# Gathers issued ahead of their sums, and reordered norms, rows and turns around an attention

## The edit

The gathers get a list of their own: five are issued before the first sum, and behind every sum gathers are issued until they stand five ahead of the sums (two ahead in the last quarter of the feed-forward that an attention follows). In the second attention the norm units stand at other places, for the first chunk up to a job later; the rows of the third and fourth groups of tiles are made by VectorE in place of ScalarE, those of the third group ahead, during the down projection; and a turn of the output is held until a projection job has issued its first piece. In the opening, the rows of a group and their turns are interleaved, and the last group's rows follow the third group's turns.

```diff
--- before.py
+++ after.py
@@ -655,13 +655,21 @@
                 vg = [[(f, False) for f in v_group(c, g)] for g in range(NQA)]
                 nu = [(norm_unit(c, q), False) for q in range(NQA)]
                 bu = [(b_, False) for b_ in bias_units(c)]
+
                 for qc in range(NQA):
                     for m in range(2):
                         p = [(f, False) for f in proj_units(c, m, qc)]
-                        u += p[:3] + ([nu[qc - 1]] if m == 0 and qc else []) + p[3:]
+                        if m == 0 and c and qc:
+                            n_ = 1 if qc < 3 else 3
+                            p.insert(n_, nu[qc - 1])
+                        elif m == 0 and qc > 1:
+                            p.insert(1 if qc == 2 else 3, nu[0 if qc == 2 else 2])
+                        u += p
                     if qc < 2:
                         u += vg[qc]
-                u += vg[2][:2] + [nu[3], vg[2][2], bu[0], vg[2][3], bu[1]] + vg[3][:2] + [bu[2]] + vg[3][2:]
+                    elif qc == 2:
+                        u += vg[2][:1] + ([] if c else [nu[1]]) + vg[2][1:]
+                u += vg[3][:2] + [nu[3], vg[3][2], bu[0], vg[3][3], bu[1], bu[2]]
                 return u, []
             for qc in range(NQA):
                 for m in range(2):
@@ -828,7 +836,7 @@
         uq, uv = chunk_units(0)
         ready = 0
         for n_, p in enumerate(uq):
-            g = sum(n_ >= m for m in ((8, 17, 26) if a else (12, 25, 34)))
+            g = sum(n_ >= m for m in ((8, 17, 26) if a else (12, 24, 37)))
             if n_ == 0:
                 start = [k.takepr(b) for b in range(8)]
                 pfree.update({6: start[6], 7: start[7]})
@@ -844,6 +852,7 @@
             f()
         uq, uv = [], []
         nv = 0
+        late = []
         for j in range(len(steps) + LAG + 4):
             c, i = j // per, j % per
             now[0] = j
@@ -867,8 +876,10 @@
             if j == per * (CC - 1) + LAG + 1:
                 for jj in range(6):
                     pre["loadwo"](jj, [sfree[CC - 2], pvfree[CC - 2]])
-            for f in soon.pop(j, []):
-                f()
+            late += soon.pop(j, [])
+            if a or not uq:
+                while late:
+                    late.pop(0)()
             if j >= len(steps):
                 continue
             if a:
@@ -885,7 +896,11 @@
                     uv.pop(0)()
             else:
                 while uq and (55 - len(uq)) * 15 < 55 * (i + 1):
+                    was = pj["open"]
                     uq.pop(0)[0]()
+                    if pj["open"] and not was:
+                        while late:
+                            late.pop(0)()
             if i == per - 1:
                 assert not uq and not uv, (len(uq), len(uv))
         now[0] = None
@@ -1373,31 +1388,43 @@
 
         cg_free = [None] * 6
         comb = []
-        nth = [0]
-
-        def combine(t, kk):
+
+        ahead = []
+        slot_tok = []
+
+        def gather(n):
             def go():
-                i = nth[0] % 6 if nth[0] < 54 or not nxt else 2 * (nth[0] % 3) + 1
-                nth[0] += 1
-                col = 4 * t + kk
+                i = n % 6 if n < 54 or not nxt else 2 * (n % 3) + 1
                 tg = k.op("g", lambda e: e.indirect_dma_start(
-                    f["cg"][i][:], None, ys, bass.IndirectOffsetOnAxis(f["sli"][:, col:col + 1], 0)),
+                    f["cg"][i][:], None, ys, bass.IndirectOffsetOnAxis(f["sli"][:, n:n + 1], 0)),
                     waits=gone + [cg_free[i]], inc=f"cg{i}", n=16)
+                slot_tok.append((i, tg))
+            return go
+
+        def combine(n):
+            def go():
+                t = n // 4
+                i, tg = slot_tok[n]
                 xa = sb["x"][:, t * H:(t + 1) * H]
                 xt[t] = k.op("v", lambda e: e.scalar_tensor_tensor(
-                    xa, f["cg"][i][:], f["w4"][:, col:col + 1], xa, ALU.mult, ALU.add),
+                    xa, f["cg"][i][:], f["w4"][:, n:n + 1], xa, ALU.mult, ALU.add),
                     waits=[tg, xt[t]], inc="vec")
                 cg_free[i] = xt[t]
                 part(t)
             return go
-        for t in range(NT):
-            for kk in range(4):
-                comb.append(combine(t, kk))
+        for n in range(4 * NT):
+            ahead.append(gather(n))
+            comb.append(combine(n))
 
         def run_comb(n):
             for _ in range(n):
                 if comb:
                     comb.pop(0)()
+
+                done = 4 * NT - len(comb)
+                deep = 5 if done < 48 or not nxt else 2
+                while ahead and len(slot_tok) < done + deep:
+                    ahead.pop(0)()
 
         def group(g, last):
             if nxt and not last:
@@ -1419,9 +1446,14 @@
                 group(1, False)
             if n == 6:
                 group(1, True)
+            if n == 12 and nxt:
+                for t in quad[0]:
+                    nxt.norm(t)
             if n == 11 and pre:
                 for m in range(3):
                     pre["loadw"](m, 0, [hh_free[0]])
+        for _ in range(5):
+            ahead.pop(0)()
         ubanks += [2, 3]
         for n, u in enumerate(units):
             u()
@@ -1453,15 +1485,21 @@
     casts = cast_pieces()
     ncast = len(casts)
 
+    def rows_a(g, turns):
+
+        for t in range(4 * g, 4 * g + 4):
+            ln.norm_s(t)
+            if turns and t > 4 * g:
+                ln.turn(t - 1)
+        if turns:
+            ln.turn(4 * g + 3)
+
     def stats_a(g):
         for t in range(4 * g, 4 * g + 4):
             ln.stats(t)
             if g and t == 4 * g:
                 ln.shift(g - 1)
-                for u in range(4 * g - 4, 4 * g):
-                    ln.norm_s(u)
-                    if g == 1:
-                        ln.turn(u)
+                rows_a(g - 1, g == 1)
         ln.rstd(g)
 
     def lead_a(g):
@@ -1472,16 +1510,16 @@
             for t in range(4, 8):
                 ln.turn(t)
             stats_a(3)
-        else:
-            if g == 2:
-                ln.shift(3)
-                for t in range(12, 16):
-                    ln.norm_s(t)
-            for t in range(4 * g, 4 * g + 4):
-                ln.turn(t)
-        if g == 1:
+            ln.shift(3)
             for m in range(3):
                 pre["loadw"](m, 1, [xt[NT - 1]])
+        elif g == 2:
+            for t in range(8, 12):
+                ln.turn(t)
+            rows_a(3, False)
+        else:
+            for t in range(12, 16):
+                ln.turn(t)
         for _ in range(5):
             casts.pop(0)(ln.agg[NT - 1] or xt[NT - 1])
 
@@ -1523,12 +1561,13 @@
                 if g == 0:
                     for m in range(3):
                         pre["loadw"](m, 1, [pre["down"]])
+                if g == 2:
+                    for t in range(8, 12):
+                        ln.turn(t)
                 if g == 3:
                     ln.rstd(3)
-                if g > 1:
-                    ln.shift(g)
-                    for t in range(4 * g, 4 * g + 4):
-                        ln.norm_s(t)
+                    for t in range(12, 16):
+                        ln.norm(t)
                         ln.turn(t)
             paced = lambda j, tok: None
     k.op("y", lambda e: None, waits=[("dst", 16 * NT)])
```

## The computation

```python
x = x + attn_a(layernorm(x))        # x: 8 x 2048 x 1024, 16 heads of 64
x = x + ffn(layernorm(x))
x = x + attn_b(layernorm(x))        # window of 256, causal, softmax over the window
x = x + ffn(layernorm(x))

def ffn(x):
    shared = (silu(x @ shared_gate.T) * (x @ shared_up.T)) @ shared_down.T   # 2048 hidden
    topk_idx, w = route(x)                                   # 4 of 16 experts
    combine = zeros(S, 16); combine[s, topk_idx] += w
    h = silu(einsum('sc,ech->esh', x, gate)) * einsum('sc,ech->esh', x, up)   # 256 hidden
    return shared + einsum('esh,ehc->sc', h * combine.T[:, :, None], down)
```

## Baseline

| what | value |
|---|---|
| time, median of 3 runs | 2590.36 us (2546.81 to 2793.42) |
| profiled execution | 2545.49 us |
| its span (slowest core) | 2543.9 us |
| PE busy | 2212.1 us (87%) |
| VectorE busy | 1302.9 us (51%) |
| ScalarE busy | 1160.5 us (46%) |
| GpSimd busy | 631.7 us (25%) |
| granted TensorE clock, mean of that core | 0.955 |

### One profiled run, no edit

One profiled execution on the slowest core, in us unless ns is written; L12 is line 12 of the kernel. 1 busy time (PEld: TensorE's weight loads), 2 busy tenths in 40 slices (PEclk: granted clock), 3 DMA queues, 4 the chain that ended last, 5 costly groups with the idle time before them and its releaser, 6 DMA issues.

```text
span 2543.9 us, 50971 instructions; the slowest of 8 cores (2523.7 to 2543.9 us)
## 1 busy us (share of the span) xinstructions
PE 2212.1 (87%) x18510; PEld 1155.0 (45%) x18756; DVE 1302.9 (51%) x2728; ACT 1160.5 (46%) x1482; POOL 631.7 (25%) x741
## 2 busy tenths in 40 slices
PE   3799999998898997999979578888989999999886
PEld 1455554455443444455434245545444454445333
DVE  5455555552478523444458424444777334444457
ACT  3599999999431113444222144545231034444110
POOL 2001111111000124455346200000000145554345
PEclk9899999997899999999999789999999999999998
DMA  9526666554042348778768411110241368877789
GB/s 206 71 31 93 93 89 93 85 80 60 20 150 67 129 152 274 245 267 284 262 218 262 118 22 26 22 18 2 61 150 66 144 215 276 271 255 264 255 279 317
DMA packets 115571, 381.10 MB, mean 150 GB/s; under 512 B 33402, under 2 KB 33914, under 8 KB 108032
## 3 DMA queue, kind: packets, MB, share of 16 engines
q0 software_dynamic: 79760, 258.63, 40.2%
q1 hardware_dynamic: 35568, 119.19, 12.2%
HBM read 530.29 MB, written 138.41 MB: 263 GB/s over the span
## 4 chain that ended last, share of the span: by engine, by line
PE 61%; DMA 13%; ACT 10%; DVE 8%; issue 7%; POOL 1%; DVEq 0%; SPq 0%; ACTq 0%; POOLq 0%
PE PP L478 23%; PE PP L1204 10%; PE PP L1322 9%; ACT eb L715 7%; PE PP L1260 6%; DMA cg<-ys,sli 5%; DMA wx<-wex_bf,wi 5%; PE PP L904 4%; PE PP L1346 4%; PE PP L1310 2%; PE PP L396 1%; ACT xn L401 1%; DVE x L1387 1%; DVE eb L740 1%; PE PP L1336 1%
## 5 line engine op out<-in xcount | busy, mean ns | idle before, releaser
L715 ACT ACTIVATE eb<-PP,bias 128x1024 bf16<-128x1024 f32 (+3 forms) x640 | 647.8, 1068 | 126.9 <-PE PP L478 97.1
L1204 PE MATMUL PP<-xn,sgb 128*128 128x512 bf16 x2004 | 469.3, 387 | 46.0 <-DVE hh L1215 35.9
L1204 PEld LDWEIGHTS PP<-xn,sgb 128*128 128x128 bf16 x2048 | 200.8, 100 | 297.2 <-issue 79.6
L478 PE MATMUL PP<-xn,w 128*128 128x512 bf16 x926 | 273.1, 401 | 49.8 <-DVE aoT L759 23.8
L1313 ACT COPY xT<-PP 128x1024 bf16<-128x1024 bf16 x160 | 161.9, 1012 | 293.0 <-PE PP L1310 289.4
L478 PE MATMUL PP<-Q,K 64*128 64x512 bf16 (+1 forms) x1744 | 249.9, 325 | 26.1 <-ACT eb L715 22.0
L1212 ACT ACTIVATE sil<-PP 128x512 bf16<-128x512 f32 x128 | 76.3, 597 | 388.9 <-PE PP L1204 245.4
L1329 DVE TENSOR_TENSOR hb<-sib,PP 128x256 bf16<-128x256 bf16 x160 | 67.4, 421 | 309.7 <-ACT sib L1327 287.0
L1260 PE MATMUL PP<-U,hh 128*128 128x512 bf16 x1004 | 222.5, 381 | 1.1
L1387 DVE SCALAR_TENSOR_TENSOR x<-cg,w,x 128x1024 f32<-128x1024 f32 x128 | 163.7, 1282 | 105.5 <-DMA cg<-ys,sli 102.7
L1355 DVE COPY yst<-PP 128x1024 f32<-128x1024 f32 x160 | 195.1, 1219 | 43.8 <-PE PP L1346 31.0
(11 more groups left out here) (187 smaller groups left out, 3017.4 us busy)
## 6 DMA issues: line engine op xcount, KB each, us to landing
ys<-yst SPq DMA_DIRECT2D x160, 512.0 KB
sgb<-sgsu_bf POOLq DMA_DIRECT2D x64, 512.0 KB, 3.9
wex_bf<-wex POOLq DMA_DIRECT2D x96, 256.0 KB, 4.0
x<-xin SPq DMA_DIRECT2D x16, 512.0 KB, 18.3
sgsu_bf<-sgsu POOLq DMA_DIRECT2D x32, 256.0 KB, 11.2
xr<-U SPq DMA_DIRECT2D x32, 256.0 KB, 2.0
U<-sd_bf SPq DMA_DIRECT2D x16, 512.0 KB, 8.4
U<-sd_bf POOLq DMA_DIRECT2D x16, 512.0 KB, 6.5
```

The lines of the kernel that those rows point to most:

```text
L478: return k.op("t", lambda e: e.matmul(out, lhsT, rhs, start=start, stop=stop), waits=waits, inc="mm" if inc else None)
L715: texp[j] = k.op("s", lambda e: e.activation(dst, src, AF.Exp, bias=pre["bias"][:, c % 2:c % 2 + 1], scale=0.125), waits=[s_tok[j], info[c ...
L1204: tk = k.mmw(bnk, lambda e, cc=cc: e.matmul(P[bnk], f["sgb"][n % 2][:, gu * 1024 + cc * 128:gu * 1024 + cc * 128 + 128], xcol(cc, q0, QCA) ...
```

## Measured

New time over old: 0.9682, so faster.

The changed kernel takes 2472.72 us (median of 4 runs, 2457.03 to 2480.6), against 2573.61 us before (median of 4 runs, 2546.81 to 2793.42). The ratio is 0.9682, 95% interval 0.9595 to 0.977, so the change is 3.2% faster. The profiled executions took 2545.49 us before and 2473.51 us after.

The account below looks back on a forecast made before the run. The tensor engine was taken to bound the kernel, with gains from its idle time: 18, 10, 22, 24 and 7 us, 81 in sum. From 2545 us, with some given back, this gave 2470 us, range 2430 to 2528.

Parts of the forecast that it names:

- Inside the second attention: Second attention: of 38.1 us on the copy out of the turns' bank, three more pieces behind a job's first cover 24 us.
- Start of the second attention: Before the second attention: later norms fill perhaps 8 us, rows by VectorE, four made ahead, take some 14 us: 22 us.
- Gathers, first feed-forward: First feed-forward's closing stretch, 45.5 us without a matmul, some 20 counted in the second attention's lead: 18 us gain.
- Gathers, second feed-forward: Second feed-forward: DMA engines already 0.88 busy at 296 GB/s, so gathers that start earlier mostly queue: 10 us gain.
- Opening: Opening of the kernel: of 10.4 us on copies and the waits on rows, 7 us gained.
- Given back: Whole kernel: some of the 81 us sum is taken as given back, for a forecast of 2470 us from 2545.
- The way named for no gain: Earlier gathers take shared weights' bandwidth; attention's freed time becomes waits for VectorE's masks and evictions: some 35 us stay, 2510 us.

## Looking back

### Why the prediction was right

The forecast was 2470 us from 2545; the profiled execution took 2473.5. The main cause of the gain is that a turn of the second attention's output is now held until a projection job has issued its first piece: with the turns put back to their step alone, that attention took 296.0 us instead of 267.6, which is 28.4 of the 92.7 us that the stretches gained. On the way into that attention, with one part put back to the old state at a time, the time grew by 21.6 us for the rows made by VectorE, 12.3 for the gathers and 12.0 for the norms' places.

All five mechanisms named were at work, but the close total is partly luck, in two ways. The forecast added up waits alone, 81 us of them; TensorE's idle time fell by 70.3 us in these stretches. Another 22.2 us came from a term that the forecast did not have: the same matmuls took less time, as the granted clock rose from 0.86 to 0.94 on the way into the second attention and from 0.97 to 0.99 inside it. And the slowest core of these two executions shows 72 us of the 92.7, while the ratio of 0.9682 is worth about 81 us of 2545.

- **Inside the second attention** (forecast 24 us): 34.8 us, 302.4 to 267.6. The forecast took the 38.1 us in which matmuls waited for the copy out of the turns' bank as mostly coverable, and that is right: these waits left the list, and with the turns put back 25.0 us of them returned. Idle time fell by 26.7 us; the other 8.5 us are the matmuls' own time, which the forecast put at nothing. What it held back for norms wanting the same bank was too much, though the norms' new places do cost: with the old order of units and the turns still held, the attention took 259.3 us, 43.1 less than before and 8.3 less than in the changed kernel, and the new waits for ScalarE's copies of Q, K and V (9.0 us) were not in the list. Why these waits come with the new places was not tested further. The Trainium skill, Perfetto Trace Analysis, section Matmuls, asks that matmul groups rotate through banks so that one's evacuation overlaps the next group's matmuls; the trace agrees, for the hold does that with two banks and takes 38.1 us of waits to none.
- **Start of the second attention** (forecast 22 us, as 8 of an 18.8 us wait for squares by later norms and 14 of a 19.2 us wait by rows on VectorE): 33.2 us, 58.1 to 24.9. Part of this is a shifted mark, since 76 matmuls moved ahead of the last sum; from the last matmul of the first feed-forward's routed blocks to the first exponential of the second attention's softmax, where both kernels run the same matmuls, the gain is 43.6 us (251.7 to 208.1), gathers included. Put back alone, the norms' places cost 12.0 us of that, the rows 21.6 and the gathers 12.3, 45.9 in sum, so the parts nearly add up. The step that was mis-sized is the rows: their wait went whole (19.2 to 0.3 us) and not by 14. And the clock was left out: of the 43.6 us, 31.0 are idle time and 12.1 the matmuls' own. On the slowest cores about the same 295 matmul records were busy 37.57 us at a granted clock of 0.68 before, and 31.45 us at 0.83 after, 0.68 and 0.83 being means of stretches spent at 1.2 and at 2.4 GHz. The squares still cost 12.8 us.
- **Gathers, first feed-forward** (forecast 18 us): the stretch from the last block's matmul to the last sum is 9.7 us shorter, with 76 more matmuls in it; with the gathers put back beside their sums alone, the closing took 11.8 us more, and 12.3 us more to the first exponential. The step that failed is to count the matmuls' wait for VectorE's product as removable. It went, from 13.6 us (median of eight cores), but the same matmuls then waited 13.4 us for the shared expert's weights, whose loads GpSimd issues behind the gathers. Issuing these loads from SyncE brought 5.1 us back.
- **Gathers, second feed-forward** (forecast 10 us): 3.8 us. The reason given, that the DMA engines were nearly full, was right and should have been carried to its end: they were 0.91 busy at 300 GB/s before and 0.91 at 290 GB/s after, in 151 and 157 us. With the weights issued by SyncE the stretch stayed at 171.8 us, 0.93 busy at 304 GB/s; with the first five gathers later it took 170.3. Whether more than two buffers for the weights would help was not tested. The Trainium skill, DMA: Bandwidth & Descriptors, section Issuing engines are not separate DMA queues, says that transfers issued by different engines run on the same 16 DMA engines and interleave. The trace agrees here, with a change of 0.1 us in the stretch.
- **Opening** (forecast 7 us): 11.2 us. On the slowest cores TensorE's waits for ScalarE's copies fell from 10.4 to 2.8 us and those for rows from 32.0 to 26.6; no run isolated this part.
- **Given back** (forecast 6 of 81 us): the untouched stretches gave back 2.9 us in the medians. The metric is the slowest core, though, and the spans of the eight cores lay 20 us apart in the profiled execution before and 43 us after. This is not shown to come from the change: the other executions behind the ratios lay 21 to 54 us apart before and 20 to 46 after. The slowest core after lost its time in the stretches around the blocks (578 and 576 us against medians of 568.9 and 566.3), which the change does not touch.

The way named for no gain, bandwidth taken from the shared weights while the attention's freed time turns into waits for VectorE, was real in the closings, with 13.4 and 14.8 us of waits for these weights; but inside the attention the waits for VectorE stayed as they were (4.8 and 5.2 us for the largest that was left).

### What to carry to other kernels

Cut two traces at marks between which both kernels run the same matmuls, and split each stretch into idle and busy time: a mark that other work can cross moves gain from one stretch to its neighbour, as 76 matmuls did here. A wait that is taken away can pay more than its length, as here 31.0 us of idle time brought 43.6 us with a granted clock that rose from 0.86 to 0.94; a sum of waits alone leaves this out. A wait that changes its name and keeps its size (13.6 us for a product, then 13.4 us for weights) shows that removing the first releaser was not enough, so look for what stands behind it before pricing it. Turns in a shared bank, with 26 waits of about 1.5 us each for the copy out of it, left no such wait in the list once a few matmuls that need another bank were issued in between.

### What the runs showed of the hardware

The clock's price shows in one kind of instruction in the kernel before, core 4, ahead of the second attention: eight turns of one row took 0.61 us at a granted clock of 1.00 (2.4 GHz, 1444 to 1450 us) and 1.01 us at 0.50 (1.2 GHz, 1451 to 1463 us). TensorE had been at work from 1438 us on after a wait of 18.8 us, and around the fall it waited some 2 us ahead of each row's turns.

```profile
1446.94 0.61 PE L396 MATMUL PP<-cbf_sb,row 128*128 128x128 bf16 x8 [1.96 <-ACT row L374]
1453.02 1.01 PE L396 MATMUL PP<-cbf_sb,row 128*128 128x128 bf16 x8 [2.38 <-ACT row L374]
```

A row of 128x1024 from f32 to bf16 costs VectorE less than ScalarE: in the changed kernel, and then in the one before,

```profile
L381 DVE TENSOR_SCALAR row<-x,lnmv,lnr x8: 807/808/812, 1392.1 to 1433.9; 128x1024 bf16<-128x1024 f32 x8
```

```profile
L374 ACT ACTIVATE row<-x,lnm,lnr x8: 1239/1242/1242, 1445.6 to 1476.7; 128x1024 bf16<-128x1024 f32 x8
```

(minimum, median and maximum in ns, then the first and last start in us). The rows' move thus shortens each by 0.43 us, besides taking it out of ScalarE's order. And with all eight cores at work, the cores that were read moved 290 to 304 GB/s in the second closing with their DMA engines 0.91 to 0.93 busy, whichever engine issued the loads.
